# Rows of the query and key stacks dealt out over the partitions, a second copy of the scratch, and a new order of steps

## The edit

1. **Rows dealt out.** Block r of a stack stood in partitions 16r to 16r+15. Now its 16 rows stand in partitions r, r+6, ..., r+90 (`dst[r:STACK:PARTS, :]`). The products over 96 rows have the same summands in another order.
2. **Scratch doubled.** `qk_scratch` has a copy for even and one for odd batches. `g_out_0` waits for the `g_in` of two batches before, and `g_first`, `g_mid`, `g_low` wait only until the previous batch's own part has been written out.
3. **New `ORDER`** for all five engines.

```diff
-    scratch = nc.dram_tensor("qk_scratch", [3, 2 * T * D], BF16).ap()
+    scratch = nc.dram_tensor("qk_scratch", [2, 3, 2 * T * D], BF16).ap()
...
-                    if has(i):
-                        sp.wait_ge(S["qk_in"], before(i, PER["qk_in"]))
+                    if has(i, 2):
+                        sp.wait_ge(S["qk_in"], before(i, PER["qk_in"], back=2))
...
-                sp.dma_start(scratch[n].rearrange("(u p n) -> p u n", p=P, n=2 * HD),
+                sp.dma_start(scratch[k, n].rearrange("(u p n) -> p u n", p=P, n=2 * HD),
...
-                            sp.dma_start(dst[r * HD:(r + 1) * HD, :].rearrange("d (h n) -> d h n", h=HEADS),
-                                         scratch[n].rearrange("(w h d n) -> w d h n", w=2, h=HEADS, d=HD)[w]
+                            sp.dma_start(dst[r:STACK:PARTS, :].rearrange("d (h n) -> d h n", h=HEADS),
+                                         scratch[k, n].rearrange("(w h d n) -> w d h n", w=2, h=HEADS, d=HD)[w]
...
             def g_first(i, k):
-                    act.wait_ge(S["qk_in"], before(i, PER["qk_in"]))
+                    act.wait_ge(S["hi_out"], before(i, PER["hi_out"]))
...
             def g_mid(i, k):
-                    act.wait_ge(S["qk_in"], before(i, PER["qk_in"]))
+                    act.wait_ge(S["mid_out"], before(i, PER["mid_out"]))
...
             def g_low(i, k):
-                    dve.wait_ge(S["qk_in"], before(i, PER["qk_in"]))
+                    dve.wait_ge(S["low_out"], before(i, PER["low_out"]))
...
-    "e_score_12 b_max_4 c_hid_3 b_max_5 g_x2t b_max_6 e_out_2 b_max_7 e_score_13 e_score_14 g_qkv_0 "
+    "b_max_0 b_max_1 e_score_11 b_max_2 e_score_12 b_max_3 e_out_2 b_max_4 g_x2t b_max_5 e_score_13 "
...
```

More of the change, by code:

```diff
@@ L98 @@
 ORDER = (
[4 rows of a table removed]
-    "e_outt_0 a_prt b_max_14 e_outt_1 b_max_15 a_attn w_turn_1:+1 e_ont c_ms e_wo a_xt:-1 b_maxt_t c_y "
[14 rows of a table removed]
-    "e_outt_norm_1 b_max_read_15 g_rest b_maxt_0 a_res1 c_ms_read b_maxt_1 a_bn g_low a_mean e_res "
-    "b_maxt_sb e_bn a_norm1 e_mean e_norm c_res c_bn a_xt_lo:-1 w_qkv_split_1 w_qkv_split_2 w_scale_0 "
[6 rows of a table removed]
[20 rows of a table added]
+    "c_ms_read b_maxt_0 b_maxt_1 g_rest a_res1 b_maxt_sb a_bn g_low e_res a_mean e_bn e_mean a_norm1 "
+    "e_norm c_res "
[4 rows of a table added]
 ).split()
```

## What the kernel has to compute

```python
x = layernorm(x + L0_attn(x))   # q, kv = x@W.T; DFT over 16 features a head; normalised;
                                # cumulative sum over positions; product; inverse DFT; @W_o.T
x = layernorm(x + L0_ffn(x))    # 8 experts: gate, argmax, rank-8 update, mix
x = layernorm(x + L1_attn(x))   # 16 heads of 16 features:
                                #   softmax(Q @ K.T / 4) @ V, then @ W_o.T
x = layernorm(x + L1_ffn(x))    # 256 -> 1024 ternary weights, relu^2, rms norm, -> 256
```

## Baseline

| | us |
|---|---|
| Median of 3 runs | 904.76 (904.55 to 907.71) |
| The profiled execution's own time | 901.82 |
| Its span in the trace | 898.6 |
| Granted TensorE clock, mean share | 0.886 |
| PE / DVE / ACT / POOL busy | 700.2 / 597.0 / 449.5 / 410.0 |
| DMA, share of 16 engines' span (queue q1) | 54.2% |

### Its profile

The page is one execution under the profiler, slowest core; times in us unless marked ns, Lnnn a source line. Parts: engine busy times, 40 slices in busy tenths (PEclk is TensorE's granted clock), DMA queues, the critical chain, the costliest instruction groups (busy, mean ns, idle before and its releaser), DMA issues.

```text
span 898.6 us, 14775 instructions
## 1 busy us (share of the span) xinstructions
PE 700.2 (78%) x5100; PEld 552.5 (61%) x5100; DVE 597.0 (66%) x1429; ACT 449.5 (50%) x897; POOL 410.0 (46%) x601
## 2 busy tenths in 40 slices
PE   3335657878989898989898889898979796967773
PEld 2324535466868676857686767576868584745462
DVE  4875456668888686868696878695869595626020
ACT  0103313547475656565657575656575656553630
POOL 3202020205564555554546565545555464434754
PEclk8558757889999899989999999898999998979866
DMA  5100666666667567574848485849393939390000
GB/s 180 59 0 13 66 76 67 75 68 75 69 86 77 79 68 86 67 88 53 101 53 103 52 103 59 96 48 108 36 118 37 106 36 107 37 106 3 12 12 12
DMA packets 298170, 60.57 MB, mean 67 GB/s; under 512 B 237352, under 2 KB 293616, under 8 KB 298096
## 3 DMA queue, kind: packets, MB, share of 16 engines
q1 hardware_dynamic: 298096, 59.63, 54.2%
HBM read 38.38 MB, written 20.97 MB: 66 GB/s over the span
## 4 chain that ended last, share of the span: by engine, by line
PE 30%; DMA 23%; DVE 19%; SPq 12%; issue 8%; POOL 4%; ACT 2%; POOLq 0%; DVEq 0%; ACTq 0%
DMA qk_scratch<-qk_part 13%; DMA kT<-qk_scratch 9%; SPq L418 7%; PE pA L590 7%; PE pB L606 6%; DVE nmax L1236 5%; SPq L446 4%; PE pC L707 4%; PE pO L658 3%; PE pS L632 2%; PE pA L529 2%; DVE spec L1080 2%; PE pC L729 1%; POOL hid_lo L1445 1%; PE pS L682 1%
## 5 line engine op out<-in xcount | busy, mean ns | idle before, releaser
L1236 DVE TENSOR_REDUCE nmax<-pB 128x2 f32<-128x512 f32 x256 | 167.9, 678 | 87.5 <-PE pB L606 86.5
L862 ACT ACTIVATE pt<-pS 128x512 f32<-128x512 f32 x256 | 149.1, 602 | 75.0 <-PE pS L632 74.0
L606 PE MATMUL pB<-kT,qT 96*128 96x256 bf16 x512 | 104.0, 306 | 51.5 <-DMA kT<-qk_scratch 48.0
L632 PE MATMUL pS<-qT,kT 98*128 98x256 bf16 x512 | 97.0, 294 | 25.7 <-DMA qT<-nmaxT 20.0
L1422 POOL TENSOR_TENSOR hsum<-hsum,hsq 128x512 f32<-128x512 f32 x48 | 63.5, 1322 | 95.8 <-ACT hsq L902 95.8
L606 PEld LDWEIGHTS pB<-kT,qT 96*128 96x128 bf16 x512 | 42.4, 107 | 87.3 <-DMA kT<-qk_scratch 52.5
L1417 POOL TENSOR_TENSOR hh<-hr 128x512 f32<-128x512 f32 x64 | 68.4, 1069 | 40.7 <-ACT hr L890 40.7
L707 PE MATMUL pC<-x3T,w1T 128*128 128x256 f32 x256 | 81.4, 343 | 5.0 <-ACT hr L890 2.7
L1445 POOL TENSOR_TENSOR hid_lo<-hh,hid 128x512 fp32r<-128x512 f32 x64 | 81.8, 1278 | 1.3
L632 PEld LDWEIGHTS pS<-qT,kT 98*128 98x128 bf16 x512 | 45.2, 105 | 58.9 <-DMA qT<-nmaxT 21.0
L707 PE MATMUL pC<-x3T_lo,w1T 128*128 128x256 f32 x256 | 74.0, 315 | 0.0
(11 more groups left out here) (175 smaller groups left out, 1754.4 us busy)
## 6 DMA issues: line engine op xcount, KB each, us to landing
qk_scratch<-qk_part SPq DMA_DIRECT2D x48, 256.0 KB, 6.5
qT<-qk_scratch SPq DMA_DIRECT2D x96, 128.0 KB, 4.5
kT<-qk_scratch SPq DMA_DIRECT2D x96, 128.0 KB, 5.4
xa<-in_x SPq DMA_DIRECT2D x16, 256.0 KB, 5.1
v_scratch<-qkv SPq DMA_DIRECT2D x16, 256.0 KB, 5.8
v_heads<-v_scratch SPq DMA_DIRECT2D x16, 256.0 KB, 5.8
out_y<-y SPq DMA_DIRECT2D x16, 256.0 KB, 5.4
pt<-in_wfc SPq DMA_DIRECT2D x1, 1024.0 KB, 7.3
```

The lines of the kernel that those rows point to most:

```text
L606: ins = pe.matmul(pB[h % 2][:, s * T:(s + 1) * T], qT[k][0:STACK, u * P:(u + 1) * P], kT[k][0:STACK, h * T:(h + 1) * T], start=True, stop= ...
L632: ins = pe.matmul(pS[h % 2][:, s * T:(s + 1) * T], kT[k][:, u * P:(u + 1) * P], qT[k][:, h * T:(h + 1) * T], start=True, stop=True)
L862: act.activation(pt[:, (h // 4) % 2, h % 4].rearrange("p s n -> p (s n)"), pS[h % 2][:], ACT.Exp, scale=HD ** -0.5).then_inc(S["probs"], 1)
L1236: dve.tensor_reduce(nmax[:, h * SIDES:(h + 1) * SIDES], pB[h % 2][:].rearrange("p (s k) -> p s k", s=SIDES), AX.X, ALU.max, negate=True).t ...
```

## On the chip

New time over old: 0.934, so faster.

| us | before | after |
|---|---|---|
| Median of 4 runs | 905.25 (904.55 to 907.71) | 845.51 (844.65 to 849.45) |
| Profiled execution, its span | 901.82, 898.6 | 849.45, 847.4 |
| First b_max_0; last b_max_0 | 124.1; 804.4 | 125.6; 753.7 |
| Mean of the 15 turns; from the last b_max_0 to the end | 45.35; 94.2 | 41.88; 93.7 |

The ratio is 0.934, with a 95% interval of 0.932 to 0.937. The prediction was 854, range 835 to 886. The profiled execution was the slowest of the four after, so the spans differ by 51.2 and the medians by 59.7; single times of this trace, its start above all, are to be read with that.

The account below looks back on a forecast made before the run. Bound: the chain of qk_scratch writes and kT loads, with PE's wait and half clock behind it. 15 turns x (45.35 - 42.3) = 45.8, plus 4.6 at the start, took 901.8 to 851.4; median 854, range 835 to 886.

Parts of the forecast that it names:

- half clock: PE's granted clock of 0.50 (1.2 GHz) behind a wait on kT: some 1.9 us in many turns, expected to go.
- R: The end of a turn's last maximum on DVE, from which the prediction counts the steps up to the next b_max_0.
- The rows dealt out: Loads of part 0 into the stack: 0.55 us each instead of 1.03, with 0.47 for the issue as lower bound.
- A turn of 42.3: From one b_max_0 to the next: 19.2 + 22.8 = 42.0, plus 0.3 for small waits, against 45.35 us.
- The first ring: From the first write at 98.99 to b_max_0 at 124.09: gets the loads' part, 4.6 us.
- The new order alone gains almost nothing: On SP, before faster loads are counted: part 2's write issued at R + 10.7, before at R + 11.1.
- the ring: Chain from R over nmaxT, SP's queue, part 2's write and loads to b_max_0, and on to R: 44.1 to 39.4 us.
- rival B: Loads no faster dealt out, part 1's later write decides, PE waits 3.0 us on kT: +23, 927 us; chance 0.08.
- The scratch at nothing: Doubled qk_scratch costs nothing: SP reaches g_out_0 18 us after the last load landed, so neither wait holds anything.
- A: Another wait takes the place: PE's wait on nmaxT stays, mix comes no earlier; turn 43.8, 877 us; chance 0.14.
- C: No change: faster loads pay for the later part 1, new waits eat the rest; within 4.5 us, 905; chance 0.04.
- D: More than forecast: DVE's maxima start without gaps, 41 us a turn, gain 70, 835 us; chance 0.04.

Follow-up runs that it names:

- 4: The change with one copy of qk_scratch and the old waits, so dealt-out rows and new ORDER only: median 845.62 us, ratio 0.939 to the kernel before.
- 12: The change with a_sums moved back behind g_gate2_7 on DVE: median 840.76 us, ratio 0.928 to the kernel before.
- experiment 1: The kernel before with the rows dealt out and nothing else: median 837.61 us, ratio 0.930.
- 2: The kernel before with the second copy of qk_scratch and the looser waits alone: median 905.49 us, ratio 1.002.
- experiment 6: The change with SP's old list, v's and part 1's writes ahead of b_rows: median 875.31 us, ratio 0.968 to the kernel before.
- experiment 3: The kernel before with the new ORDER and nothing else: median 916.34 us, ratio 1.017.

## Afterwards

### Why the prediction was right, and where it was not

The total was right (854 for 845.5) and so was the mechanism of the gain: narrow destination, faster loads, no wait on `kT`, hardly any half clock (a mean clock of 0.99), PE next in line. That the profiled run came so close (851.4 forecast, 849.45 measured) is luck: the turns gave 6.3 us more than forecast and the start 6.1 less. The median came out 8.5 us under the 854. Its parts, in the profiled runs:

| | predicted | measured |
|---|---|---|
| 15 turns | -45.8 | -52.1 |
| start (124.1 before) | -4.6 | +1.5 |
| end | 0 | -0.5 |

The steps of one turn, in us from R (438.6):

| | predicted | measured |
|---|---|---|
| `nmaxT` ready | 2.4 | 2.6 (441.27) |
| part 1's write issued, landed | 4.1, 10.4 | 5.0, 11.1 |
| part 2's write issued, landed | 10.7, 16.5 | 12.2, 18.3 |
| last load landed | 20.2 | 21.6 |
| `mix` ready | 18.3 | 19.0 |
| PE at b_max_0 | 22.8 (23.1 with the 0.3) | 23.2 |

- **The rows dealt out.** The load was taken at 0.55 us and measures 0.64 (first five) and 0.6 to 0.9 over ten turns. The term that was mis-sized is the issue: 0.47 was carried over from the old shape, and the dealt-out one takes 0.64, which is about 1 of the 1.5 us by which part 2's write is later than forecast. It cost nothing, since PE came later still: 1.6 us of slack behind the last landing.
- **A turn of 42.3** came out to the tenth in the even turns. The 15 together gained 6.3 more because the turn from batch 1 to 2 and the last one take 39.0 and 38.8: PE is busy 34.5 and 32.2 us in them, not 39.4, since stage c is not there yet in the first and a no longer in the last, and with `kT` no longer late the turn gets shorter by it. A mean over even turns was the wrong multiplier for two of fifteen.
- **The first ring.** -4.6 was right for the loads: from the first write to b_max_0 it is 20.7 us, where it was 25.1. The term that failed is the stretch ahead of that write, which the sum put at nothing: the write went out at 98.99 before, at 104.85 in the change and at 102.3 in 4. Of these 5.9 us, 3.2 are a_sums ahead of the gate's end in batch 0 (12 against 4; 4.2 up to b_max_0), where the squares on ACT are late and nothing covers it; 1.8 are the gate's first product, which begins at 75.1 in this run, at 73.3 before and in 4. The prediction had priced a_sums at its own 1.2 us a turn and not at the wait for its input.
- **"The new order alone gains almost nothing"** on the ring was too kind. It costs some 11 us without the rows (in part by rival B's mechanism, which the order brings about), 8 with them. In the steps of the prediction it was to shorten PE's chain (gate 1.6 us earlier, no wait on `nmaxT`). The wait on `nmaxT` did go, but `mix` came at R + 19.0 against R + 19.1 before, so the chain was not shorter, and the whole turns are 1 us longer than with the old order. The prediction did not work out the turn of the dealt-out rows with the old order, which experiment 1 puts at 41.3; it took R + 23.1, at which PE was ready in the old order, for PE's own time, and with fast loads it is 22.1. So it gave the order a share in a gain that the rows had alone.
- **The scratch at nothing**: right, in experiments 2 and 4.
- **Rivals.** A's first half (the wait on `nmaxT`) is what experiment 6 shows once SP's old list is back. B is what experiment 3 shows, with +6 in the 15 turns of its profiled run and not +23; another +6 is at the start. C and D did not happen to the change; D's 835 is near what rows alone reach (837.6), and its 41 us near their turn of 41.3.

### What to carry to other kernels

Spread a narrow transfer over the partitions before reordering anything around it: rows of a block dealt out over twice the partitions was worth 7% here, one line of code, and the elaborate new order around it was worth less than nothing (8 us). When a step moves forward on an in-order engine, price the wait for its inputs there and not only its duration, and look at the first batch too, where nothing covers it. Where several lists change together, test each engine's list with the others old: SP's new list was worth 30 us with DVE's new list and cost 28 without.

### What the runs showed of the hardware

- Loads of 128 KB into 16 neighbouring partitions landed 1.04 to 1.21 us apart; into 16 rows over 32 or over 96 partitions 0.6 to 0.7 in every second turn and 0.7 to 1.1 in the others. Packets and bytes were the same; their time fell (487 to 292 us of sixteen engines).
- The same transfer took longer to issue when dealt out: 0.64 us against 0.47.
- Two tensor_scalar of 0.43 us each on VectorE took 2.40 us together beside GpSimd instructions of 1.28 and 1.08 us. Moving the GpSimd work moved the stretching to the next VectorE step (1.23 to 1.69 us apiece) rather than removing it.
